# Moving the stacks of q and k from SBUF to SBUF, and cross-attention's maxima into a PSUM bank

**Profile.** How to read it: one execution, slowest core, us unless ns; L and a number is a source line. 1 busy time by engine, 2 the same in 40 slices (tenths; PEclk the granted TensorE clock), 3 DMA queues, 4 the chain that set the end, 5 groups by cost and what they waited for, 6 DMA issues and landing times.

```text
span 443.0 us, 5727 instructions
## 1 busy us (share of the span) xinstructions
PE 390.0 (88%) x2018; PEld 217.5 (49%) x2018; DVE 301.8 (68%) x557; ACT 234.9 (53%) x464; POOL 91.8 (21%) x65
## 2 busy tenths in 40 slices
PE   8899999947976796697888999889999999999993
PEld 7686899426854576583312222323245443444341
DVE  4788885699888889545999998781243553644344
ACT  3855445696434567341177888686833434334330
POOL 5028750000006787320450000050000000000000
PEclk9999999985999999999999999999999999999998
DMA  7955000000000500045154000000211111111200
GB/s 234 235 134 191 1 1 1 0 0 2 0 1 26 164 1 3 0 139 142 36 147 112 2 1 3 1 2 1 65 32 24 49 24 49 31 41 25 71 0 24
DMA packets 24449, 22.32 MB, mean 50 GB/s; under 512 B 9519, under 2 KB 18869, under 8 KB 24421
## 3 DMA queue, kind: packets, MB, share of 16 engines
q1 hardware_dynamic: 23592, 21.34, 18.0%
q0 software_dynamic: 160, 0.39, 0.3%
q10 hardware_dynamic: 669, 0.23, 0.2%
HBM read 18.12 MB, written 3.70 MB: 49 GB/s over the span
## 4 chain that ended last, share of the span: by engine, by line
PE 56%; DVE 24%; POOL 8%; ACT 4%; issue 3%; DMA 3%; SPq 1%; POOLq 0%; DVEq 0%; ACTq 0%
PE ps L1238 13%; PE ps L1249 13%; DVE nm L1683 6%; PE ps L1044 5%; PE ps L1142 4%; POOL reg L513 3%; PE ps L997 3%; PE ps L1130 3%; POOL reg L484 3%; PE ps L1031 2%; DVE reg L1436 2%; PE ps L925 2%; PE ps L1119 1%; DMA qk_stacks<-reg 1%; PE ps L1053 1%
## 5 line engine op out<-in xcount | busy, mean ns | idle before, releaser
L1683 DVE TENSOR_REDUCE nm<-ps 128x2 f32<-128x1024 f32 x64 | 75.6, 1219 | 11.9 <-PE ps L1119 11.6
L777 ACT ACTIVATE reg<-ps 128x512 f32<-128x512 f32 x128 | 68.9, 602 | 21.0 <-PE ps L1130 20.2
L1768 DVE TENSOR_TENSOR reg<-reg,ffnT 128x512 f32<-128x512 f32 x64 | 42.9, 691 | 47.7 <-ACT reg L821 35.4
L821 ACT ACTIVATE reg<-ps,cols 128x512 f32<-128x512 f32 x64 | 43.6, 687 | 59.2 <-PE ps L1238 59.2
L1238 PE MATMUL ps<-xT,wreg 128*128 128x512 f32 x128 | 61.9, 609 | 0.0
L1249 PE MATMUL ps<-reg,wreg 128*128 128x512 f32 x128 | 57.8, 594 | 0.0
L1130 PE MATMUL ps<-prep,Kst 50*128 50x512 bf16 x128 | 38.2, 383 | 3.6 <-DMA prep<-mrow 2.7
L484 POOL TENSOR_TENSOR reg<-reg,sr 128x1232 f32<-128x1232 f32 x16 | 35.9, 2249 | 21.7 <-DVE sr L1447 12.9
L1044 PE MATMUL ps<-vreg,reg 128*128 128x128 f32 x320 | 38.3, 275 | 0.0
L1249 PEld LDWEIGHTS ps<-reg,wreg 128*128 128x128 f32 x128 | 23.8, 190 | 29.3 <-issue 27.8
L1044 PEld LDWEIGHTS ps<-vreg,reg 128*128 128x128 f32 x320 | 37.0, 192 | 0.7 <-issue 0.7
(11 more groups left out here) (204 smaller groups left out, 561.4 us busy)
## 6 DMA issues: line engine op xcount, KB each, us to landing
ffnT<-probs_d SPq DMA_DIRECT2D x16, 256.0 KB, 3.2
wreg<-in_L_ffn_w SPq DMA_DIRECT2D x1, 2048.0 KB, 8.8
qk_stacks<-reg SPq DMA_DIRECT2D x8, 192.0 KB, 2.9
prep<-qk_stacks SPq DMA_DIRECT2D x6, 192.0 KB, 3.8
Kst<-qk_stacks SPq DMA_DIRECT2D x6, 192.0 KB, 4.7
wreg<-in_L_xattn_w_q SPq DMA_DIRECT2D x2, 512.0 KB, 6.6
wreg<-in_L_xattn_w_k SPq DMA_DIRECT2D x2, 512.0 KB, 7.7
wreg<-in_L_xattn_w_v SPq DMA_DIRECT2D x2, 512.0 KB, 8.0
```

The source lines that it names most:

```text
L777: act.activation(Eb[:, n % NE, :], ps[:, e_bank("scores", n), :], ACT.Exp, scale=SH ** -0.5)\
L821: act.activation(hT[:, y % 2, c, :], ps[:, 2 + n % 2, :], ACT.Relu, bias=cols[:, y % E * EC + c:y % E * EC + c + 1]).then_inc(m_relu, 1)
L1683: dve.tensor_reduce(nm[:, it % 2, 2 * p:2 * p + 2, t], ps[:, bank:bank + 2, :], AX.X, ALU.max, negate=True).then_inc(a_max, 1)
L1768: dve.tensor_tensor(hT[:, y % 2, c, :], hT[:, y % 2, c, :], pbc[:, y % PB], ALU.mult).then_inc(m_scaled, 1)
```

**Starting point.**

- time, median of 3: 448.42 us (444.75 to 450.2)
- the profiled execution: 444.86 us, span 443.0 us
- TensorE / VectorE / ScalarE / GpSimd busy: 88% / 68% / 53% / 21%
- share of the chain that ended last: PE 56%, DVE 24%, POOL 8%, ACT 4%, issue 3%, DMA 3%
- shift of 11 heads (L1436), successive starts in layer 1: 153.44, 159.46, 165.47, 171.50 us
- stores of parts (SyncE's), median time to landing: 2.9 us
- loads of stacks into Kst, median time to landing: 4.7 us
- slice from 188.3 to 199.4 us: 139 GB/s moved

**Computes.**

```python
def _L1_xattn_ref(key, query, mask, w_q, w_k, w_v, w_o):
    ...
    score = jnp.einsum('bnid,bnkd->bnik', q, k) / sqrt_d
    m = mask[:, None]
    score = score * m + NEG * (1.0 - m)
    attn = jax.nn.softmax(score, axis=-1)
    out = jnp.einsum('bnij,bnjk->bnik', attn, v)
    out = jnp.einsum('bnlj,njk->blk', out, w_o)
    return out

def _L1_ffn_ref(x, conv_w, ..., ln2_g, ln2_b):
    H, dh = (HEADS, D // HEADS)                      # 16 heads of 8
    xt = conv(transpose(x), conv_w)                  # 3 taps
    qkv = transpose(xt + conv_b) @ wqkv.T + bqkv
    q, k, v = jnp.split(qkv, 3, axis=-1)
    scores = jnp.einsum('bhqd,bhkd->bhqk', q, k) / jnp.sqrt(jnp.float32(dh))
    attn = jax.nn.softmax(scores, axis=-1)
    ...                                              # wo, layer norm, 8 experts, layer norm

x = x + tanh(g_xattn[0]) * _L0_xattn_ref(_layernorm(x), ctx, ctx, ...)
x = x + tanh(g_ffn[0]) * _L0_ffn_ref(_layernorm(x), ...)
x = x + tanh(g_xattn[1]) * _L1_xattn_ref(ctx, _layernorm(x), mask, ...)
x = x + tanh(g_ffn[1]) * _L1_ffn_ref(_layernorm(x), ...)
```

**Modification.** The DRAM tensor and the loads are gone. Each part goes straight into the rows of the stacks, one transfer of 8 rows for each half and slot: 24 transfers for each sequence, on the queues of SyncE (12), ScalarE (6, first sequence) and GpSimd (6, then 12). The first scores of a sequence wait for all its transfers. In layer 1's cross-attention VectorE copies the 11 maxima into PSUM bank 7 and shifts with them from there; the waits between the shift and GpSimd's work are dropped; all output products of that cross-attention use bank 6, and each waits for the residual before it.

```diff
         def part_store(eng, b, q, n, done=None):
             slots = [i for i in range(len(SLOTS)) if SLOTS[i][q] == n]
             ...
             for h in range(2):
-                dst = stack_d[b, q, h].rearrange("(s d) (g t) -> (d g) s t", d=SH, g=SG)
-                src = parts[HALF * h:HALF * (h + 1), n, q, :].unsqueeze(1)
-                eng.dma_start(dst[:, slots[0]:slots[-1] + 1:step], src.to_broadcast([HALF, len(slots), S]))\
-                   .then_inc(done or parts_out[b], 16)
-        def stack_load(eng, b, q, quads):
-            at = slice(2 * quads[0], 2 * quads[-1] + 2)
-            for h in range(2):
-                eng.dma_start((Qst, Kst)[q][HALF * h:HALF * h + MROW, b, at],
-                              stack_d[b, q, h].rearrange("r (g t) -> r g t", g=SG)[:, at]).then_inc(stacked[b][quads[0]], 16)
+                src = parts[HALF * h:HALF * (h + 1), n, q, :]
+                for slot in slots:
+                    row = HALF * h + SH * slot
+                    eng.dma_start((Qst, Kst)[q][row:row + SH, b].rearrange("d g t -> d (g t)"), src).then_inc(done or parts_out[b], 16)
 ...  # SyncE
-            for q, n in ((0, 0), (1, 0), (0, 1)):
-                sp.wait_ge(part[q], n + 1)
-                part_store(sp, 0, q, n)
-            sp.wait_ge(parts_out[0], 16 * 8)
-            sp.wait_ge(pool_out, 16 * 4)
-            for quads in LOADS[0]:
-                for q in range(2):
-                    stack_load(sp, 0, q, quads)
+            for q in range(2):
+                sp.wait_ge(part[q], 1)
+                part_store(sp, 0, q, 0)
             max_row(0)
-            for n in range(3):
-                sp.wait_ge(qk_cut, 2 * n + 1)
-                for q in range(2):
-                    part_store(sp, 1, q, n)
+            sp.wait_ge(qk_cut, 1)
+            for q in range(2):
+                part_store(sp, 1, q, 0)
             max_row(1)
-            sp.wait_ge(parts_out[1], 16 * 12)
-            for quads in LOADS[1]:
-                for q in range(2):
-                    stack_load(sp, 1, q, quads)
 ...  # GpSimd
             for u in range(T, 2 * T + 1):
-                if u < 2 * T:
-                    pool.wait_ge(cx_sub, u + 1)
                 if u > T:
                     norm(u - 1)
                 if u + 2 < 2 * T:
                     masked(u + 2)
 ...
+            pool.wait_ge(qk_cut, 5)
+            for n in (1, 2):
+                for q in range(2):
+                    part_store(pool, 1, q, n, pool_out[1])
 ...  # ScalarE
             cross(1)
+            act.wait_ge(part[0], 2)
+            part_store(act, 0, 0, 1)
             act.wait_ge(part[1], 3)
             part_store(act, 0, 1, 2)
 ...  # TensorE
+        def out_bank(u):
+            return 6 if u >= T else 6 + u % 2
 ...
-                        if j >= 2:
+                        if l and j:
+                            pe.wait_ge(cx_res, u)
+                        elif j >= 2:
                             pe.wait_ge(cx_res, u - 1)
                         for r in range(RT):
-                            last = pe.matmul(ps[:, 6 + u % 2, 0:D], PT[:, u % 2, r * P:(r + 1) * P], VO[:, b, r, :],
+                            last = pe.matmul(ps[:, out_bank(u), 0:D], PT[:, u % 2, r * P:(r + 1) * P], VO[:, b, r, :],
                                              start=(r == 0), stop=(r == RT - 1))
 ...
-                if quad in stacked[b] and t == 0 and p == 0:
-                    pe.wait_ge(stacked[b][quad], 16 * 4)
+                if it % QUADS == 0 and t == 0 and p == 0:
+                    pe.wait_ge(parts_out[b], 16 * (12 if b else 18))
+                    pe.wait_ge(pool_out[b], 16 * (12 if b else 6))
 ...  # VectorE
+                banked = ps[:, 7, 0:DVE_HEADS]
 ...
                 def shift(i):
                     u = T + i
                     src = heads(Pb[:, u % NP, 0:HK])
                     dve.wait_ge(cx_max, u + 1)
-                    dve.wait_ge(cx_add, min(i + 2, T) if i else 1)
-                    dve.tensor_tensor(src[:, 0:DVE_HEADS], src[:, 0:DVE_HEADS], mx[:, u % 2, 0:DVE_HEADS].unsqueeze(2)
+                    dve.tensor_copy(banked, mx[:, u % 2, 0:DVE_HEADS]).then_inc(cx_banked, 1)
+                    dve.wait_ge(cx_banked, i + 1)
+                    dve.tensor_tensor(src[:, 0:DVE_HEADS], src[:, 0:DVE_HEADS], banked.unsqueeze(2)
                                       .to_broadcast([P, DVE_HEADS, KEYS]), ALU.add).then_inc(cx_sub, 1)
```

More of the change, by code:

```diff
@@ L75, in flamingo_gated_two_layers @@
         probs_d = nc.dram_tensor("probs_d", [B, E, S], F32, kind="Internal").ap()
-        stack_d = nc.dram_tensor("qk_stacks", [B, 2, 2, MROW, SG * S], BF16, kind="Internal").ap()
         x_sb = sb("x_sb", [P, T, D])
@@ L221, in flamingo_gated_two_layers @@
         parts_out = [sem(f"parts_out{b}") for b in range(B)]
-        pool_out = sem("pool_out")
-        LOADS = [((0,), (1,), (2, 3)), ((0, 1), (2, 3))]
-        stacked = [{quads[0]: sem(f"stacked{b}{quads[0]}") for quads in LOADS[b]} for b in range(B)]
+        pool_out = [sem(f"pool_out{b}") for b in range(B)]
         a_mrow = [sem(f"a_max_rows{n}") for n in range(2)]
@@ L239, in flamingo_gated_two_layers @@
         last_gate = sem("last_gate")
+        cx_banked = sem("cx_maxima_in_bank")
         x1_pool = sem("x1_pool")
@@ L256, in tr_bank @@
         def tr_bank(n, b):
-            return CBANK[b][0] if n == 3 else {(0, 0): 2, (1, 1): 6, (2, 0): 3}.get((n, b), 7)
+            return CBANK[b][0] if n == 3 else {(0, 0): 2, (1, 1): 6, (2, 0): 3, (2, 1): 6}.get((n, b), 7)
         JOBS = ([("ctx", 0, 0)] + [("Q", 0, i) for i in range(2)] + [("K", 0, i) for i in range(3)]
@@ L531, in _ @@
             pool.wait_ge(part[1], 2)
-            part_store(pool, 0, 1, 1, pool_out)
+            part_store(pool, 0, 1, 1, pool_out[0])
             pool.wait_ge(part[0], 3)
-            part_store(pool, 0, 0, 2, pool_out)
+            part_store(pool, 0, 0, 2, pool_out[0])
             pool.wait_ge(cx_nrm, 2 * T)
             pool.wait_ge(qk_ev, 2)
-            pool.wait_ge(parts_out[0], 16 * 8)
-            pool.wait_ge(pool_out, 16 * 4)
+            pool.wait_ge(parts_out[0], 16 * 18)
+            pool.wait_ge(pool_out[0], 16 * 6)
             pool.wait_ge(a_cut, 2)
@@ L1453, in residual @@
                     dve.wait_ge(cx_o, u + 1)
-                    dve.scalar_tensor_tensor(x_sb[:, i, :], ps[:, 6 + u % 2, 0:D], tg[:, l:l + 1], x_sb[:, i, :],
+                    dve.scalar_tensor_tensor(x_sb[:, i, :], ps[:, out_bank(u), 0:D], tg[:, l:l + 1], x_sb[:, i, :],
                                              ALU.mult, ALU.add).then_inc(cx_res, 1)
```

**Predicted.** Cross-attention was taken as bound by a closed 6.02 us ring, the hand-over by the stacks' last load. -2.0 - 1.0 + 1.3, taken as about -2 us from 448.4, gave 446.5 us, range 441.5 to 451.0.

**After the run.** Change in run time: +1.8%.

The changed kernel took 456.83 us (451.32 to 457.39, 4 runs) against 448.43 us before; the ratio is 1.0175, interval 1.0121 to 1.0228. So it is slower by 8.4 us (5.4 to 10.2 by the interval), outside the predicted range and on the other side; whether it is slower by more than 2% stays open. The profiled execution took 456.97 us, span 455.1 us. That of before took 444.86 us, span 443.0 us, and was among the fastest of its runs (444.75 to 450.2), so the two traces differ by 12.1 us, more than the medians.

A forecast was written before the change was run, and what follows sets the result against it.

The forecast's parts named there:

- the other side: The outcome of a slower kernel, about 468 us if transfers into 8 rows crawl; slower by over 2% given 0.05.
- Cross-attention gives back about 2 us: Layer 1's cross-attention: four or five periods of 6.02 us shorten to about 5.6 us, giving back about 2 us.
- the new period: Time per tile in layer 1's cross-attention after the change, forecast at about 5.6 us instead of 6.02, held by TensorE.
- the ring: Cross-attention's closed 6.02 us cycle: GpSimd normalises and masks, VectorE waits for the mask, then shifts, GpSimd waits for the shift.
- The shared output bank costs 1.3 us: End of cross-attention: last products wait for the residual in bank 6, adding 1.3 us before the second layer norm.
- The stacks win 1 us, at most: Hand-over to self-attention: dropping the stacks' store and reload wins at most 1 us, as sequence 1's convolution stands ahead.
- The wait of 0.97 us: TensorE's wait at the hand-over to self-attention for the stacks' last load, in the kernel before.
- The three terms: The forecast's sum: cross-attention -2.0 us, stacks -1.0 us, shared output bank +1.3 us, taken as about -2 us.
- The crawl of the 8-row transfers: Stack transfers into 8 rows: 1.57 MB at a third of 139 GB/s takes 34 us, kernel about 468 us.

**Why the prediction was wrong.**

The main cause of the measured outcome: **in this kernel a transfer of 64 KB that ends in only 8 rows of SBUF holds the DMA engines about twice as long and lands in 6 us instead of 2.2 to 2.3 on GpSimd's queue.** TensorE therefore waited 4.14 us for the first stacks, and 6.24 us for a block of row maxima that had to land while the second sequence's transfers were under way. Shown by changing the transfers' destination alone: the same pieces from the same rows on the same queues, sent into 64 rows of SBUF, landed in 2.2 us on GpSimd's queue, and into DRAM in 2.3; GpSimd's 1.2 MB then took 1.0% of the DMA engines' span instead of 2.0%. The kernel with the DRAM destination took 440.6 us where the changed one took 456.8; about 2 us of this lie ahead of the transfers, where its execution was granted a clock of 1.00 from 130 to 150 us and the changed kernel's 0.86 and 0.97.

More packets are not the reason: ScalarE's queue had fewer with 8 rows (941 against 989 with 64 rows) and still took 0.7% of the span instead of 0.4%. Nor is TensorE's reading of the stacks: the first sequence's transfers crawled before anything read them (97 GB/s at a share of 0.61, 190 to 200 us). As each transfer has 64 KB, 8 rows also mean 8 KB a row instead of 1 KB; no run separates the two.

The Trainium skill, "SBUF — State Buffer", section "Door 1: The DMA port swizzle (why `[64,N]` ≈ `[32,N]`)", says that DMA bandwidth depends on how many of SBUF's 16 ports the rows reach, and that 4 neighbouring rows share one. By it 8 rows reach 2 ports and 64 rows 8; the direction agrees with 6.0 against 2.2 us here, but no run here varied the rows between 8 and 64.

Point by point:

- *Cross-attention gives back about 2 us, as TensorE holds the new period at 5.6 us: right in that the ring opens, wrong in what holds the period, and under-sized.* Successive shifts came 5.39 us apart instead of 6.02; between them the chain runs through VectorE alone, its 5.14 us of work and 0.25 for the copy and its wait. The convolution began 2.6 us earlier in the changed kernel's trace, where the granted clock was 0.86 from 130 to 140 us and 0.97 to 150, and 4.5 us earlier (178.86 against 183.38 us) in the kernel with the DRAM destination, which has the same cross-attention and was granted 1.00 there. With cross-attention's part alone the kernel took 444.35 us, 4.5 us less than before (ratio 0.9882, interval 0.9816 to 0.9948); this holds the cost of the next point too. The shift from PSUM overlaps GpSimd's normalising with neither stretched: 1.04 and 2.25 us, as before. The Trainium skill, "SBUF — State Buffer", section "SBUF: two separate sides", says that of a VectorE instruction with two SBUF inputs and a GpSimd instruction that reads SBUF the one that starts first has the port they share to itself until it ends, and the other waits; that the shift with both in SBUF would have been held up is not shown by a run here.
- *The shared output bank costs 1.3 us: right.* TensorE waited 1.23 us for the residual, and the lead of the convolution shrank from 2.6 us for sequence 0 to 1.1 for sequence 1.
- *The stacks win 1 us, at most, as the convolution of sequence 1 stands ahead: the landing time was wrong, and the 1 us was not theirs to win.* The prediction had all transfers landed by 205.5 us, from issue times and landing times of transfers to and from DRAM. SyncE's twelfth was issued at about 198.1 us and took 9.7 more; TensorE waited 4.14 us, and the first product came at 207.91. This is the first step that failed. Without late stacks the first product comes 1.9 us after that convolution's first taps begin: so it did, at 203.75 us, in the run with cross-attention's part alone, whose stacks still went through DRAM. The wait of 0.97 us had gone without any direct transfer. (The three terms add up to -1.7, which the prediction rounds to -2; nothing hangs on it.)
- *The second sequence was left out of the sum: the step that cost most.* Its 24 transfers have no term, as if they were hidden behind the first sequence's work. They kept the DMA engines busy from about 222 to 240 us (share 0.86 at 102 GB/s in the last ten), and a transfer of the row maxima, 4 KB and on the path, had to pass among them: 7.5 us instead of 1.7. With the second sequence alone put back through DRAM that wait was 0.34 us and the kernel took 447.85 us; the block sent on ScalarE's queue instead still took 7.46 us, so it is not the order in SyncE's queue.
- *The crawl of the 8-row transfers was named as the way to the other side*, at 34 us and 468 us in all, and given little chance. The mechanism was the right one; its size was about a factor of two in the engines' time, and it met the path in two places.

By medians the 8.4 us divide as follows, one kernel against the next: -4.5 us for cross-attention's part; about +3.5 for the first sequence's transfers (447.85 - 444.35); about +9.4 for the second's (from -1.0 to +8.4 us against before). What the lower clock costs is inside these figures.

In the traces the 12.1 us divide into -1.1 at the convolution of sequence 1 (about -3 with a clock of 1.00 from 130 to 150 us), +3.2 to the first product, +1.3 behind it, where the clock stood at 0.76, +2.0 until the second block is issued, with the clock at 0.60 and 0.71, +5.7 until it lands, and +1.0 behind, with the clock at 0.50 and 0.85. So about 4 us behind the hand-over are work at the lower of TensorE's two levels. With TensorE kept busy ahead of the first wait, by products whose results nobody reads, the clock stayed at 1.00 to 220 us and the 1.3 us were not lost, but TensorE waited 7.41 us for the second block all the same: this clock is not the root of the late landing. The 2.0 us, on the other hand, are not shown to come from the 8 rows. With 64 rows, where the transfers landed in 2.2 us and the second block in 1.79, the same stretch took 14.0 us, at a clock of 0.55 from 240 to 245 us; it took 13.9 in the changed kernel and 11.9 before.

What stays open: why the clock fell again at 225 us, when TensorE had been granted 1.00 from 215 to 225 us and met only the short gaps of this stage. In the same stage it also fell with TensorE kept busy ahead of the first wait (0.93 in 220 to 230) and with 64 rows, not with the second sequence through DRAM nor with the 24 pieces into DRAM. Open too is why it was below 1.00 from 130 to 150 us in some executions.

**What to carry to other kernels.**

Price a transfer by the rows it ends in as well as by its bytes: taking a trip through DRAM out can lose if the direct transfer reaches few rows (here 6.0 us into 8 rows, 2.2 into 64). When a batch of transfers is moved off the path, look for the small transfers that stay on it during that time, on any queue. Before two executions are compared late in their traces, see whether they were level ahead of the change. And a change of several parts is predicted part by part, the ones that are "hidden" included.

**What the runs showed of the hardware beyond this.**

A store of 24 small transfers to DRAM, 64 KB each, landed in 2.1 us (SyncE's queue), 2.3 (GpSimd's) and 2.8 (ScalarE's), as medians, and moved at 252 GB/s at a DMA share of 0.87 in its busiest five microseconds; many small transfers were not the trouble. A 4 KB transfer between rows of SBUF took 1.72 us with the DMA engines free and 7.5 us among the 8-row transfers, on SyncE's queue and on ScalarE's. The granted clock differed in executions of nearly the same work: behind the wait at the hand-over (205 to 215 us) it stayed at 1.00 with the second sequence through DRAM, where TensorE had waited 3.31 us, and was 0.90 and then 0.76 in the changed kernel, where it had waited 4.14.
